# A scan over blocks of 16 steps: decay products kept over a group of eight blocks instead of a state rescaled between blocks

### What is the reference?

```python
A = -jnp.tanh(A_log)
Ad = 1.0 + dt * A                      # decay of each step and state
Bd = Bm * jnp.minimum(jnp.linalg.norm(xn, axis=-1, keepdims=True), 1.0)
def step(h, inputs):
    ad, bd, xt, ct = inputs
    h = jnp.clip(h * ad[:, :, None] + bd[:, :, None] * xt[:, None, :], -10.0, 10.0)
    yt = jnp.einsum('bd,bdh->bh', ct, h)
    return (h, yt)
```

### What was edited?

The product of the decays now runs through the whole group: a block's product starts from the last product of the block before, and only the first block of a group starts from 1. The write between two blocks of a group goes away, and the ring places are counted without it: one extra place for each group in place of one for each block. The waits for TensorE's reads are counted anew to match (`quads_read`).

```diff
         def entry(j, s):
-            return (j * (BT + 1) + s + 1) % RING
+            return (j * BT + s + j // GB + 1) % RING
+
+        def quads_read(j, s):
+            place = j * BT + s + j // GB - RING
+            if place < 0:
+                return 0
+            g, step = divmod(place, BT * GB + 1)
+            return (BT * GB * g + min(step, BT * GB - 1)) // 4 + 1
...
             def scan(s, j):
                 par = j % 2
-                if s == 0 and j:
-                    dve.wait_ge(s_h, BT * j)
-                    k = j % GB
-                    if k:
-                        nc.vector.tensor_scalar(ring[:, entry(j, -1), :], ring[:, entry(j - 1, BT - 1), :],
-                                                cum[par ^ 1][:, BT - 1:BT], cf[par][:, 2, 0:1], ALU.mult, ALU.mult).then_inc(s_keep, 1)
-                    else:
-                        nc.vector.memset(ring[:, entry(j, -1), :], 0.0).then_inc(s_keep, 1)
-                    dve.wait_ge(s_keep, j)
+                if s == 0 and j and j % GB == 0:
+                    dve.wait_ge(s_y, quads_read(j, -1))
+                    nc.vector.memset(ring[:, entry(j, -1), :], 0.0).then_inc(s_keep, 1)
+                    dve.wait_ge(s_keep, j // GB)
                 step = BT * j + s
-                if s >= RING:
-                    dve.wait_ge(s_y, QUADS * j + (s - RING) // 4 + 1)
-                elif j and s < RING - 1:
-                    dve.wait_ge(s_y, QUADS * (j - 1) + (BT + s + 1 - RING) // 4 + 1)
+                if quads_read(j, s):
+                    dve.wait_ge(s_y, quads_read(j, s))
...
             def derived(s, e):
                 if s == 13:
                     par = e % 2
                     dve.wait_ge(s_cf[par], 16 * (e // 2 + 1))
-                    nc.vector.memset(cum[par][:, 0:1], 1.0)
-                    nc.vector.tensor_tensor_scan(out=cum[par][:, 1:BT], data0=cf[par][:, 2, 1:BT], data1=ones16[:, 1:BT],
-                                                 initial=1.0, op0=ALU.mult, op1=ALU.mult).then_inc(s_cum, 1)
+                    if e % GB:
+                        nc.vector.tensor_tensor_scan(out=cum[par][:], data0=cf[par][:, 2, :], data1=ones16[:],
+                                                     initial=cum[par ^ 1][:, BT - 1:BT], op0=ALU.mult, op1=ALU.mult).then_inc(s_cum, 1)
+                    else:
+                        nc.vector.memset(cum[par][:, 0:1], 1.0)
+                        nc.vector.tensor_tensor_scan(out=cum[par][:, 1:BT], data0=cf[par][:, 2, 1:BT], data1=ones16[:, 1:BT],
+                                                     initial=1.0, op0=ALU.mult, op1=ALU.mult).then_inc(s_cum, 1)
```

### Where does the old version spend its time?

How to read it: one execution, slowest core, us unless ns; L and a number is a source line. 1 busy time by engine, 2 the same in 40 slices (tenths; PEclk the granted TensorE clock), 3 DMA queues, 4 the chain that set the end, 5 groups by cost and what they waited for, 6 DMA issues and landing times.

```text
span 2168.6 us, 36662 instructions
## 1 busy us (share of the span) xinstructions
PE 1907.0 (88%) x13764; PEld 1314.1 (61%) x13764; DVE 1686.0 (78%) x2843; ACT 1159.3 (53%) x2416; POOL 558.9 (26%) x486
## 2 busy tenths in 40 slices
PE   5888888898999999999999999999999976776767
PEld 4877778776676666666667666666666642222222
DVE  3556565689888888889988888888888887777774
ACT  4234333465555566666666655556665655545543
POOL 1122212223322322232233333323223222122121
PEclk9999899999999999999999999999999998888887
DMA  6011011167777676777766677767767779999995
GB/s 277 21 55 35 31 31 57 33 169 194 195 195 193 182 188 180 190 198 196 193 187 191 186 195 195 192 188 187 188 179 187 196 193 243 238 229 245 235 228 130
DMA packets 128016, 369.97 MB, mean 171 GB/s; under 512 B 27216, under 2 KB 28240, under 8 KB 126944
## 3 DMA queue, kind: packets, MB, share of 16 engines
q1 hardware_dynamic: 127840, 367.63, 63.7%
HBM read 333.23 MB, written 34.34 MB: 169 GB/s over the span
## 4 chain that ended last, share of the span: by engine, by line
PE 54%; issue 19%; DVE 14%; ACT 8%; POOL 3%; DMA 2%; SPq 1%; POOLq 0%; ACTq 0%; DVEq 0%
PE pi L833 17%; PE pa L833 10%; PE pa L956 8%; DVE ring L630 5%; PE ps L826 5%; PE pa L840 5%; DVE xc L705 4%; PE py L929 4%; PE ps L910 3%; ACT xc L492 2%; ACT prob L473 2%; PE ps L858 2%; PE ps L881 1%; DVE x_t L674 1%; POOL zb L397 1%
## 5 line engine op out<-in xcount | busy, mean ns | idle before, releaser
L630 DVE CUSTOM_DVE_ANT_0 ring<-ring,xb,top 128x1024 f32<-128x1024 f32 x512 | 734.2, 1434 | 60.1 <-ACT xb L448 49.2
L448 ACT ACTIVATE xb<-xb,bq 128x1024 f32<-128x1024 f32 x512 | 586.9, 1147 | 334.3 <-DMA xb<-xn_d 306.2
L929 PE MATMUL py<-ring,c_bd 128*32 128x512 f32 x2048 | 277.4, 664 | 126.5 <-DVE ring L630 126.5
L364 POOL TENSOR_TENSOR prob<-prob,rinv 128x512 f32<-128x512 f32 x128 | 134.1, 1051 | 601.1 <-DVE rinv L667 601.1
L705 DVE SCALAR_TENSOR_TENSOR xc<-xr,cvec,xc 128x128 f32<-128x128 f32 x768 | 261.6, 407 | 0.6 <-ACT xc L492 0.5
L833 PEld LDWEIGHTS pi<-xn_t,w 128*128 128x128 f32 x2048 | 245.7, 199 | 14.5 <-issue 10.0
L833 PE MATMUL pi<-xn_t,w 128*128 128x128 f32 x2048 | 248.7, 282 | 3.3 <-DVE x_t L690 3.3
L956 PE MATMUL pa<-w_out,z_t 128*128 128x512 f32 x512 | 241.2, 618 | 0.0
L929 PEld LDWEIGHTS py<-ring,c_bd 128*32 128x32 f32 x2048 | 57.5, 116 | 269.8 <-issue 176.3
L473 ACT ACTIVATE prob<-ps,nmax 128x128 f32<-128x128 f32 x512 | 177.3, 356 | 5.9 <-DVE nmax L662 5.9
L956 PEld LDWEIGHTS pa<-w_out,z_t 128*128 128x128 f32 x512 | 96.6, 198 | 119.4 <-issue 119.4
(11 more groups left out here) (128 smaller groups left out, 2900.5 us busy)
## 6 DMA issues: line engine op xcount, KB each, us to landing
xb<-xn_d SPq DMA_DIRECT2D x512, 512.0 KB, 5.6
xn_d<-xn_tok SPq DMA_DIRECT2D x128, 128.0 KB
zb<-xn_d SPq DMA_DIRECT2D x32, 512.0 KB, 5.3
x_tok<-in_x SPq DMA_DIRECT2D x32, 256.0 KB, 2.6
s_res<-in_cond SPq DMA_DIRECT2D x32, 256.0 KB, 4.4
s_res<-in_x_t SPq DMA_DIRECT2D x32, 256.0 KB, 8.2
x_d<-thg SPq DMA_DIRECT2D x128, 64.0 KB
x_o<-x_d SPq DMA_DIRECT2D x32, 256.0 KB, 4.8
```

The source lines that it names most:

```text
L364: nc.gpsimd.tensor_tensor(prob[:, j], prob[:, j], rinv[:, 4 * j:4 * j + 4, None].to_broadcast([P, 4, T]), ALU.mult).then_inc(s_pr, 1)
L448: nc.scalar.activation(xb[buf][:], xb[buf][:], ACT.Copy, scale=bq[e % 2][:, s:s + 1]).then_inc(s_u, 1)
L630: nc.vector._custom_dve(bass.dve_ops.TENSOR_ADD_SAT, out=ring[:, entry(j, s), :], in0=ring[:, entry(j, s - 1), :], in1=xb[step % XBUF][:], ...
L929: last = nc.tensor.matmul(py[32 * col:32 * col + 32, H * half:H * half + H], c_bd[j % 2][:, s, :], ring[:, entry(j, s), H * half:H * half ...
```

### How long did it take before?

| what | value |
| --- | --- |
| time, median of 3 runs | 2164.77 us (2162.27 to 2166.21) |
| profiled execution, its own time | 2170.38 us |
| its span | 2168.6 us |
| TensorE (PE) busy | 1907.0 us (88%) |
| VectorE (DVE) busy | 1686.0 us (78%) |
| ScalarE (ACT) busy | 1159.3 us (53%) |
| GpSimd (POOL) busy | 558.9 us (26%) |
| the step of the scan, L630, on DVE | 734.2 us, 512 times, mean 1434 ns |
| DMA queue of the loads and stores | 367.63 MB, 63.7% of 16 engines' span |

### What did the forecast say?

TensorE was taken to bound boundaries up to about 1850 us (21 writes, nothing), the DMA engines at 0.99 after. Seven writes, at most 5.6 us, were halved to about 3 us, giving 2162 us, range 2152 to 2168 us.

### What happened to the run time?

About level: a run takes 0.36% less time than it did.

The changed kernel takes 2158.45 us (median of 15 runs, 2157.26 to 2162.23), the kernel before 2166.24 us beside it: 0.9964 of the time, 95% interval 0.9954 to 0.9973, or 7.8 us less. The profiled execution took 2161.32 us, its span is 2159.5 us. VectorE is busy for 1656.0 us instead of 1686.0; TensorE is busy as long as before.

A forecast was written before the change was run, and what follows sets the result against it.

The forecast's parts named there:

- within 0.2%: Whole kernel: time within 0.2% of the kernel before, chance 0.50; faster by over 0.2% had 0.34, slower 0.16.
- TensorE bounds the boundary in most of the run: Block boundaries up to about 1850 us: TensorE sets the time and VectorE catches up, so removing writes there gains nothing.
- all 21 writes before 1850 us were counted as nothing: 21 of the 28 writes, up to about 1850 us: 0 us gained, judged from the boundary near 1209 us.
- half of the price in the last blocks: Seven writes after 1850 us: bound seven times 0.80, or 5.6 us; half taken, about 3 us, for the full queue.
- The dip of the DMA share to 0.91: Just behind a boundary after 1850 us: busy VectorE holds up requests, about 0.9 us of transfer lost.
- Looser waits for ring places bring nothing: Waits for ring places: loosening them gains nothing, since VectorE hardly waits for TensorE's reads.
- The way to a slower time: Steps moved earlier beside GpSimd's products: seven more stretches of 1.8 us, about 2177 us; slower by over 0.2%, chance 0.16.

### Why was the prediction right in its direction and too small in its size?

**The cause.** The write between blocks, which the change removes, was the whole of the gain, within the noise. With all 28 writes put back and everything else left as changed, the kernel took 2167.46 us, 1.0005 of the time before. It cost time at the first boundary, about 2.6 us, and at the nine boundaries of the last ten blocks, about 6.2 us together; at the other 18 of its 28 places it cost nothing that shows. Together that is 8.8 us, beside 7.8 us measured for the change and 9.0 us between the changed kernel and the one with all writes back.

**Forecast and measurement.** The forecast was 2162 us, faster by about 3 us, with "within 0.2%" as the likeliest outcome. Measured were 2158.45 us and 0.36% (0.27 to 0.46%). The time lies in the range of 2152 to 2168 us; the direction was right, and the size forecast was less than half of the measured one.

**TensorE bounds the boundary in most of the run: right.** The prediction gave no value to the writes in the stretch where matmuls follow each other without a wait. With 18 of them put back, before blocks 2 to 21, the kernel took 2156.98 us, no more than without, and every block still took 58.48 us on average.

**The step that failed first: all 21 writes before 1850 us were counted as nothing.** The reading of one boundary in the middle was carried over to places where TensorE has less to do. At the first boundary there is no finished block to multiply out, and TensorE waited for VectorE: 3.25 us before, 1.63 us after. Behind the longer wait the granted clock stood at 0.50 for some 3 us, and the next 32 matmuls took 5.47 us instead of 3.84. A write of 1.34 us, as it took there, was thus worth 2.6 us. Two more of the 21, before blocks 22 and 23, stand where attention is ending or over; they were put back only together with the other seven, so what each of them cost is not known.

**The step that failed second: half of the price in the last blocks.** The prediction let VectorE, late behind a boundary, hold up the next requests, and took off half of the write's time because the full DMA queue would take it back. That the price hangs on the place behind the boundary was right: with the nine writes put back at these boundaries the kernel took 2164.64 us; with the same nine before step 8 of the block, where VectorE waits for rows, it took 2159.85 us. The sum was mis-sized twice: seven writes where nine were tested, and 0.40 us for each where 0.69 us was measured on average, close to the write's whole 0.80 us. (The nine cost 6.2 us against the changed kernel, and 4.8 and 7.7 us against the kernels with nine writes in the middle of the block and with the 18 earlier ones.) The dip of the DMA share to 0.91, from which the prediction read 0.9 us lost, stood at one boundary; over nine such places, in windows of 8 us, the share before was 0.94 on average. The full queue took back little: in the window from 8 to 16 us behind a block's last product the share was 0.91 with the writes at the boundary and 0.98 with them in the middle.

**Looser waits for ring places bring nothing: right.** They were in place in the kernel with all 28 writes back, which took 2167.46 us, no less than before.

**The way to a slower time did not come.** The prediction feared that the steps, moved earlier, would stretch more beside GpSimd's products; the mean of all 512 went from 1434 to 1415 ns.

**Left open.** The first boundary was not timed by itself; its 2.6 us is read from traces, two with the write there (55.82 and 55.95 us for the block) and six without (53.24 to 53.58 us). In the timed runs the kernel with all 28 writes took 2.8 us more than the one with the last nine alone, which agrees but lies within the noise. How the last nine writes pass their time on to the end is not shown. The DMA share behind them speaks for late requests; with a fifth row buffer, meant to test that, they still cost 8.7 us, but there seven of the nine had grown to 2.12 to 2.27 us beside a product of GpSimd, so that this test does not decide.

### What carries over to other kernels?

One steady period of a pipeline says nothing of its first and last ones: look at each boundary where a stage is not running yet or no longer, and price a removed instruction there by itself. The price of an instruction depends on its place and not on its engine's busy share: nine writes cost 6.2 us at the start of a block, and eight steps later no more than 1.4 us, which is within the noise. Where the DMA engines look full, look at the windows just behind a synchronisation point; a dip of the share there may be time that an earlier request gets back. A fifth row buffer, which was only a test here, took off 14 us more.

### What did the runs show of the hardware?

TensorE waits of 3.25 and 3.38 us, in the two executions with the write before block 1, were followed by about 3 us at the lower granted clock (0.50, 1.2 GHz); waits of 1.62 to 1.63 us at the same place, in the six without it, by none. Of the 3.3 us by which TensorE came through the 32 matmuls behind the wait sooner, 1.6 us were this clock.

The same write of 128 x 1024 elements took 0.80 us alone, 1.34 us beside GpSimd's product with the mask, and 2.25 us beside its product with the row of D. Whenever it met such a product, nine times in three executions, it ended 0.54 to 0.56 us after that product did, whether it had begun 0.8 or 1.6 to 1.7 us before that end (507.29 against 506.74 us, 2060.47 against 2059.91 us). The Trainium skill, "Trainium Architecture — The Big Picture", section "What this means for kernel authors", says that VectorE and GpSimd share one pair of ports, and that it is an exclusive lock and not a split of the bandwidth. These times agree with it: whatever its start, the last 0.55 us of the write's 0.80 came only when GpSimd's product had ended.

A small load of coefficients (24 KB), asked for behind the rows (512 KB each), landed later when one more row was on its way. In the last blocks VectorE could use it on average 9.9 us after it was asked for with five row buffers (seven loads that VectorE waited for), and 7.5 us with four (six loads). VectorE waited for it up to 4.6 us with five and up to 2.2 us with four.
